# A new order of work on all engines, with two warm-up products behind the first weight product

## The diff under test

The lists of calls of ScalarE, VectorE, GpSimd and TensorE are put in a new order over the whole kernel; the list of loads stays. Of the instructions: the warm-up operand is a tile of zeros set by VectorE in place of the identity, with 10 products ahead of g0 (9 before) and 2 behind it (14 before). The halves of x_T have semaphores of their own. The products of y are split in high and mixed parts. The value bias bv is added where the attention output is copied, and the constant row that carried it (two products, one addition) goes. The attention output product is split by the half of the features. The core of the diff, with the orders cut to their beginning:

```diff
-        b1row, crow = rows2[:, 0], rows2[:, 1]
+        b1row, bo_row = rows2[:, 0], rows2[:, 1]
...
-                sp.dma_start(XT[0][:, d], x_t[0][:, d]).then_inc(xt_in[0], 16)
+                sp.dma_start(XT[0][:, d], x_t[0][:, d]).then_inc(xt0_in[d], 16)
             sp.dma_start(stv0, wv0).then_inc(wv0_in, 16)
             sp.dma_start(adj_n[:, :, :], adj).then_inc(adj_in, 16)
-            sp.dma_start(XT[1], x_t[1]).then_inc(xt_in[1], 16)
+            sp.dma_start(XT[1], x_t[1]).then_inc(xt1_in, 16)
...
             constants()
+            w4_sum()
+            w3_sum()
             degree_roots()
-            w4_sum()
+            w3_less_w4()
+            w1_low()
             squares(0, 0)
             squares(0, 1)
             all_squares(0)
             row_norms(0)
-            w3_sum()
-            w3_less_w4()
+            direct_low("wk")
             rstd_of(0, 0, 0)
             rstd_of(0, 0, 1)
+            x1_norm(0, 0)
             w5_sum()
...
-                act.wait_ge(xt_in[b], 16 * (2 - b))
+                act.wait_ge(xt0_in[d] if b == 0 else xt1_in, 16)
...
             def adj_low_sum(c):
                 act.wait_ge(adjT_l, 2)
+                if c == 0:
+                    act.wait_ge(deg_s, NT)
...
-                copy(OT[b][:, H, gr, cq], ps[:, out_bank(m), cq]).then_inc(ot_h, 1)
-
+                nc.scalar.activation(OT[b][:, H, gr, cq], ps[:, out_bank(m), cq], ACT.Identity,
+                                     bias=cols[:, BV, gr:gr + 1]).then_inc(ot_h, 1)
...
+            row_sum(0)
+            row_sum(1)
             xT_hi(0, 0)
             xT_hi(0, 1)
+            row_sum(2)
             g0_hi()
+            adjacency(0)
             wv0_hi()
             xT_hi(1, 0)
+            adjacency(1)
+            row_sum(3)
             y_hi(0, 0)
-            y_hi(0, 1)
             xT_hi(1, 1)
             values_hi(0, 0)
-            row_sum(0)
-            row_sum(1)
+            y_hi(0, 1)
             values_hi(0, 1)
-            row_sum(2)
-            row_sum(3)
             rel_hi(0, 0)
             rel_hi(0, 1)
+            w1_hi()
             rel_squares(0, 0)
+            y_hi(1, 0)
             rel_squares(0, 1)
-            y_hi(1, 0)
+            gate_weights("w4")
             y_hi(1, 1)
-            adjacency(0)
-            gate_weights("w4")
-            adjacency(1)
-            w1_hi()
+            gate_weights("wd")
             adj_low_sum(0)
+            direct_hi("wk")
             adj_low_sum(1)
             centred_squares(0, 0, 0)
             centred_squares(0, 0, 1)
+            rel_hi(1, 0)
             x1s_hi(0, 0)
-            rel_hi(1, 0)
-            gate_weights("wd")
+            x1s_hi(0, 1)
             values_hi(1, 0)
+            gate_weights("u3")
             rel_hi(1, 1)
-            x1s_hi(0, 1)
+            t_hi(0, 0)
+            rel_squares(1, 0)
+            t_hi(0, 1)
             values_hi(1, 1)
-            gate_weights("u3")
-            rel_squares(1, 0)
+            direct_hi("wv")
+            gate_weights("w5")
...
-                TT(OT[b][:, L, gr, cq], ps[:, out_bank(m), cq], f32(OT[b][:, H, gr, cq]), ALU.subtract).then_inc(ot_l, 1)
+                STT(OT[b][:, L, gr, cq], ps[:, out_bank(m), cq], cols[:, BV, gr:gr + 1], f32(OT[b][:, H, gr, cq]),
+                    ALU.add, ALU.subtract).then_inc(ot_l, 1)
...
+            warm_operand()
             xT_lo(0, 0)
+            xT_lo(0, 1)
             g0_lo()
-            xT_lo(0, 1)
             wv0_lo()
+            degrees()
             y_lo(0, 0)
+            bias_columns()
             y_lo(0, 1)
+            adjacency_low(0)
+            degree_roots()
             xT_lo(1, 0)
             xT_lo(1, 1)
             values_lo(0, 0)
             values_lo(0, 1)
-            degrees()
             rel_of(0, 0)
-            degree_roots()
             rel_of(0, 1)
             rel_lo(0, 0)
             rel_lo(0, 1)
+            adjacency_low(1)
             y_lo(1, 0)
             y_lo(1, 1)
-            adjacency_low(0)
+            gate_weights("w4")
             squares_copy(0)
...
             def busy(times):
                 for _ in range(times):
-                    mm(ps[:, CROW_BANK, 0:P], ident[:, :], ident[:, :], start=True, stop=True)
+                    mm(ps[:, WARM_BANK, 0:P], warm, warm, start=True, stop=True)
 
             def g0():
+                pe.wait_ge(consts, 4)
                 pe.wait_ge(w0_in, 16)
                 for d in range(DT):
                     for e in range(DT):
@@ -1549,16 +1548,21 @@
                 ins.then_inc(g0_ps, 1)
 
             def y_high(b, d):
-                w = W["g0"]
                 if d == 0 and b == 0:
-                    pe.wait_ge(setup_l, 1)
+                    pe.wait_ge(setup_h, 1)
                 if d == 0 and b == 1:
                     pe.wait_ge(va_l[0], 2)
                 pe.wait_ge(xT_h[b], d + 1)
                 for q in range(DT):
                     c = slice(q * P, (q + 1) * P)
-                    mm(ps[:, 4 * b + 2 + q, :], w[:, H, d, c], HTS[b][:, H, d], start=d == 0, stop=False)
-                    mm(ps[:, 4 * b + 2 + q, :], w[:, L, d, c], HTS[b][:, H, d], start=False, stop=False)
+                    mm(ps[:, 4 * b + 2 + q, :], W["g0"][:, H, d, c], HTS[b][:, H, d], start=d == 0, stop=False)
+
+            def y_mixed(b, d):
+                if d == 0 and b == 0:
+                    pe.wait_ge(setup_l, 1)
+                for q in range(DT):
+                    c = slice(q * P, (q + 1) * P)
+                    mm(ps[:, 4 * b + 2 + q, :], W["g0"][:, L, d, c], HTS[b][:, H, d], start=False, stop=False)
 
...
-            def const_row():
-                pe.wait_ge(bv_r, 1)
-                pe.wait_ge(w3_in, 16 * 2)
-                pe.wait_ge(tile_l[0], T_AT + 2)
-                for d in range(DT):
-                    ins = mm(ps[:, CROW_BANK, 0:D], bvb[:, d, :], sto[:, d, :], start=d == 0, stop=d == DT - 1)
-                ins.then_inc(crow_ps, 1)
-
...
-            def attn_out(b, c):
-                pe.wait_ge(ot_l, 4 * b + 3 + c)
-                if b == 0 and c == 1:
+            def attn_out(b, c, d):
+                pe.wait_ge(ot_l, 4 * b + 2 * d + c + 1)
+                if b == 0 and c == 1 and d == 0:
                     pe.wait_ge(x4a[0], 1)
-                if b == 1:
+                if b == 1 and d == 0:
                     pe.wait_ge(ttr, 2 * ALL)
-                natural_tiles(rows_out(b, c), OT[b], W["wo"], c, yo_ps[b])
-
-            pe.wait_ge(consts, 4)
-            busy(9)
+                tiles = rows_out(b, c)
+                for u in range(2):
+                    rows = slice((2 * c + u) * P, (2 * c + u + 1) * P)
+                    ins = mm3(tiles[:, u], OT[b][:, H, d, rows], OT[b][:, L, d, rows], W["wo"][:, H, d], W["wo"][:, L, d],
+                              d == 0 and (u == 0 or b == c == 1), d == DT - 1, True)
+                    if d == DT - 1:
+                        ins.then_inc(yo_ps[b], 1)
+
+            pe.wait_ge(warm_set, 1)
+            busy(10)
             g0()
-            busy(14)
+            busy(2)
             y_high(0, 0)
             y_high(0, 1)
+            y_mixed(0, 0)
+            y_mixed(0, 1)
             y_low(0, 0)
+            values_0(0, 0)
             y_low(0, 1)
-            values_0(0, 0)
             values_0(0, 1)
             gram(0, 0)
+            gram(0, 2)
             gram(0, 1)
-            gram(0, 2)
             gram(0, 3)
             y_high(1, 0)
             y_high(1, 1)
+            y_mixed(1, 0)
+            y_mixed(1, 1)
             y_low(1, 0)
+            y_low(1, 1)
             o_of(0, 0)
             o_of(0, 1)
-            y_low(1, 1)
             o_of(0, 2)
+            o_of(0, 3)
             squares(0)
-            o_of(0, 3)
             gram(1, 0)
+            flag()
             gram(1, 1)
-            flag()
             gram(1, 2)
             gram(1, 3)
+            lo_words = flag_value()
             values_0(1, 0)
+            t_of(0)
             values_0(1, 1)
-            lo_words = flag_value()
-            t_of(0)
+            o1_of(0, 0)
+            o1_of(0, 1)
             o_of(1, 0)
             o_of(1, 1)
-            o1_of(0, 0)
-            o1_of(0, 1)
```

More of the change, by code:

```diff
@@ L298, in store @@
                 for tiles in (half(0), half(1)) if b == 0 else (half(0), slice(2, 3), slice(3, 4)):
-                    sp.wait_ge(x4_r[b], tiles.stop)
+                    if b == 0 and tiles.start == 0:
+                        sp.wait_ge(x4_gp, 1)
+                    else:
+                        sp.wait_ge(x4_r[b], tiles.stop - (2 if b == 0 else 0))
                     settle(sp)
@@ L695, in _ @@
             first_h(0, 1)
-            centred_squares(0, 1, 1)
+            centred_squares(0, 1, 0)
             a_hi(0, 0, 0)
             a_hi(0, 0, 1)
+            centred_squares(0, 1, 1)
             x1s_hi(1, 0)
             x1s_hi(1, 1)
+            r_tanh(0, 0, 0)
```

(265 more changed lines are left out.)

458 lines of the change are left out of this document (185 added, 273 removed).

## What the kernel has to compute

```python
def _L0_gnn_ref(x, adj, Wq, Wk, Wv):
    q, k, v = x @ Wq.T, x @ Wk.T, x @ Wv.T
    rel = adj.T[None] * einsum('bnd,bmd->bnm', q, k)
    rel = rel / norm(rel, axis=2, keepdims=True)
    return einsum('bnm,bmd->bnd', rel, v)

def _L1_gnn_ref(x, adj, weight, bias):
    deg_inv_sqrt = where(adj.sum(1) > 0, rsqrt(adj.sum(1)), 0)
    return (adj * deg_inv_sqrt[:, None] * deg_inv_sqrt[None]) @ (x @ weight) + bias

def _L2_gnn_ref(x, in_mat, out_mat, ...):          # both matrices are adj
    h = x
    for _ in range(3):
        av = concatenate([in_mat @ h, out_mat @ h], -1)
        z = sigmoid(lin(av, w3) + lin(h, u3)); r = sigmoid(lin(av, w4) + lin(h, u3))
        h = (1 - z) * h + z * tanh(lin(av, w5) + lin(r * h, u5))
    return h

def _L3_gnn_ref(x, adj, Wq, bq, Wk, bk, Wv, bv, Wo, bo):   # 8 heads of 32
    scores = q @ k.T / sqrt(32) + (1 - adj) * -1e9
    return (softmax(scores) @ v) @ Wo + bo

x = layernorm(x + L0(x)); x = layernorm(x + L1(x)); x = layernorm(x + L2(x)); return layernorm(x + L3(x))
```

## The kernel as it stood

| | |
|---|---|
| time, median of 3 | 287.58 us (286.33 to 290.39) |
| the profiled execution's own time and span | 285.6 us (cores 283.6 to 285.6) |
| mean granted TensorE clock, core medians of the dies | 0.984 and 0.986 |
| TensorE busy | 269.7 us (94%) |
| VectorE busy | 214.5 us (75%) |
| ScalarE busy | 161.5 us (57%) |
| GpSimd busy | 109.9 us (38%) |
| chain that ended last | TensorE 78%, VectorE 9%, ScalarE 5%, issue 3%, DMA 2% |

### One profiled run, no edit

The page is one execution under the profiler, slowest core; times in us unless marked ns, Lnnn a source line. Parts: engine busy times, 40 slices in busy tenths (PEclk is TensorE's granted clock), DMA queues, the critical chain, the costliest instruction groups (busy, mean ns, idle before and its releaser), DMA issues.

```text
span 285.6 us, 4799 instructions; the slowest of 8 cores (283.6 to 285.6 us)
## 1 busy us (share of the span) xinstructions
PE 269.7 (94%) x1644; PEld 216.4 (76%) x1644; DVE 214.5 (75%) x512; ACT 161.5 (57%) x347; POOL 109.9 (38%) x137
## 2 busy tenths in 40 slices
PE   6999999889999999999999999998999999999990
PEld 6988877778888888887888877785777787666770
DVE  0376889979577649793375948989999969998774
ACT  1276876175347361472423612539898979998510
POOL 1015699825720057000000002005685555876631
PEclk9999999989999999999999999999899999999996
DMA  6999200000000000000000000058931743810022
GB/s 174 282 339 303 101 21 0 2 0 0 0 2 1 0 3 0 0 0 2 0 0 2 0 0 0 2 119 191 201 81 36 168 94 84 184 32 3 0 76 73
DMA packets 7944, 18.41 MB, mean 64 GB/s; under 512 B 1520, under 2 KB 1776, under 8 KB 7664
## 3 DMA queue, kind: packets, MB, share of 16 engines
q1 hardware_dynamic: 7920, 18.10, 24.5%
HBM read 8.66 MB, written 1.05 MB: 34 GB/s over the span
## 4 chain that ended last, share of the span: by engine, by line
PE 78%; DVE 9%; ACT 5%; issue 3%; DMA 2%; POOL 1%; POOLq 0%; DVEq 0%
PE ps L1496 15%; PE ps L1498 14%; PE ps L1497 14%; PE ps L1755 10%; PE ps L1519 9%; PE ps L1772 5%; PE ps L1743 5%; DMA sc<-in_w 2%; ACT sc L632 1%; DVE ra L1007 1%; PE ps L1692 1%; PE ps L1541 1%; DVE fa L1002 1%; PE ps L1547 1%; ACT fa L577 1%
## 5 line engine op out<-in xcount | busy, mean ns | idle before, releaser
L405 POOL TENSOR_SCALAR sc<-sc,rsum 128x512 f32<-128x512 f32 x64 | 43.4, 698 | 23.9 <-DVE rsum L1137 23.8
L344 POOL TENSOR_TENSOR rstd<-veps,mhalf 128x2 f32<-128x2 f32 x16 | 12.0, 753 | 103.5 <-DVE veps L1096 88.4
L632 ACT ACTIVATE sc<-sc,nmax 128x512 f32<-128x512 f32 x64 | 45.9, 721 | 0.9 <-DVE nmax L1131 0.8
L1131 DVE CUSTOM_DVE_ANT_0 sc<-ps,mask 128x512 f32<-128x512 f32 x64 | 42.0, 683 | 1.0 <-issue 0.4
L1755 PE MATMUL ps<-ident,sc 128*128 128x128 f32 x256 | 36.1, 280 | 0.7 <-ACT fa L639 0.6
L1755 PEld LDWEIGHTS ps<-ident,sc 128*128 128x128 f32 x256 | 29.5, 143 | 9.1 <-POOL sc L405 3.6
L987 DVE TENSOR_TENSOR ra<-ps,ra 128x512 fp32r<-128x512 f32 x20 | 13.6, 689 | 27.1 <-ACT ra L555 27.0
L1519 PE MATMUL ps<-adjT,ra 128*128 128x512 f32 x128 | 31.6, 399 | 0.6 <-DVE ra L1045 0.5
L1519 PEld LDWEIGHTS ps<-adjT,ra 128*128 128x128 f32 x128 | 23.7, 188 | 6.9 <-DVE ra L1045 1.0
L555 ACT CAST ra<-ps 128x512 fp32r<-128x512 f32 x20 | 11.5, 585 | 25.1 <-PE ps L1519 24.2
L1496 PE MATMUL ps<-ra 128*128 128x256 f32 (+2 forms) x56 | 19.3, 363 | 1.2 <-DVE nmax L1131 0.9
(11 more groups left out here) (197 smaller groups left out, 694.6 us busy)
## 6 DMA issues: line engine op xcount, KB each, us to landing
ra<-ra SPq DMA_DIRECT2D x32, 128.0 KB, 2.4
adjT<-ra SPq DMA_DIRECT2D x32, 128.0 KB, 2.4
sc<-in_w_T SPq DMA_DIRECT2D x3, 512.0 KB, 13.9
adj_n<-in_adj SPq DMA_DIRECT2D x1, 1024.0 KB, 9.9
fa<-in_x SPq DMA_DIRECT2D x2, 512.0 KB, 15.9
mask<-in_adj_T SPq DMA_DIRECT2D x1, 1024.0 KB, 17.8
mask<-in_qkv SPq DMA_DIRECT2D x1, 768.0 KB, 4.5
out<-xn SPq DMA_DIRECT2D x3, 256.0 KB, 2.0
```

What stands on the lines that cost most here:

```text
L405: pool.tensor_scalar(SC[:, s % RING], SC[:, s % RING], rsum[:, s:s + 1], 1.0, ALU.mult, ALU.mult).then_inc(nrm, 1)
L632: nc.scalar.activation(SC[:, s % RING], SC[:, s % RING], ACT.Exp, bias=nmax[:, s:s + 1], scale=-1.0, accum_out=esum[:, s:s + 1]).then_inc( ...
L1131: nc.vector.tensor_tensor_reduce(out=SC[:, s % RING], in0=ps[:, scores_of(g) + u], in1=mask[:, 2 * pair + u], scale=-1.0, scalar=3.0e38, o ...
```

## Measured

Run time went up by 4.2%.

The kernel after takes 300.19 us (median of 4 runs, 299.12 to 300.96) against 287.64 us before (median of 4). The ratio is 1.0423, with a 95% interval of 1.0365 to 1.0481: 4.2% slower, 12.6 us. The profiled execution has a span of 297.6 us, and the mean granted clock is 0.953 and 0.944 on the two dies, where it was 0.984 and 0.986. In some executions, whatever the kernel, the cores of one die show a lower clock and the time is longer; the ratios leave such executions out, the medians hold them.

A forecast was written before the change was run, and what follows sets the result against it. The prediction took the start to be bound by what reaches TensorE through ScalarE, which would wait for adj and adj_T. Its sum was 287.6 + 14.4 (late gram products) + 1 (restarts) - 5 (taken back) = 298 us, range 293 to 304.

The forecast's parts named there:

- The direction: Whole kernel: slower by over 2% at chance 0.91, within 2% at 0.07, faster by over 2% at 0.02.
- the main cause: Start: in-order ScalarE waits for late adj and adj_T, moving the gram products about 14.4 us later.
- The landing times: Start: adj lands at 12.5 us and adj_T at 24.3 us, 9.9 and 17.8 us after issue.
- the start of the gram products: After the y casts: near 30.8 us in place of 16.45 us, about 14.4 us later.
- One premise: Start, before the change: the kernel is bound by what reaches TensorE through ScalarE; gram products need both y casts.
- two or fourteen warm-up products make no difference here: Behind g0: two warm-up products end near 8.2 us; with two or fourteen, TensorE would wait for ScalarE.
- what comes back: Later stages: 5 us taken back in all; the strongest contrary case had 11 us, giving 292 us.
- better overlap: Between 32 and 60 us, where TensorE idles 2.6 us at mean granted clock 0.94; part of the 5 us.
- work that goes: The constant row, which the change removes; part of the 5 us taken back.
- restarts: TensorE restarting at a lower clock after waits of 7 us and more: about 1 us lost.
- gaps near 200 us: TensorE gaps near 200 us: a source of gain within the 5 us, given no size of its own.
- the split attention output: Attention output product, split by the change: a gain within the 5 us, given no size of its own.

## Review

### Why the prediction was right

**The direction, the size and the main cause held.** The forecast was 298 us, in 293 to 304, and the kernel took 300.19 us against 287.64. The cause of the loss is ScalarE's order. ScalarE takes its list in order, and the change put row sums of adj ahead of the x casts and an adjacency cast (of adj_T) ahead of the wv0 cast, though both matrices land late. With the four row sums and the two adjacency casts alone moved in the kernel before, the time was 303.46 us (ratio 1.0567). With every call on a late load put back in the kernel after, and a few neighbours of these calls with them, it was 287.41 us (ratio 1.0006). The casts of the x halves ran at 12.88 us, directly behind two row sums, where they ran at 7.35 us before. By the Trainium skill, "TensorE: Matmul & The Clock Gate", section "Architectural detail: the array is 16× 32×32, not 1× 128×128", ScalarE's queue is strictly first in, first out; the trace agrees.

**The landing times and the start of the gram products held, in part by luck.** I took 12.5 and 24.3 us for the landing of adj and adj_T from the kernel before, and 30.8 us for the gram products. Measured were 11.6, 23.0 and 31.05 us. The loads landed earlier than I had it, and the path from the adjacency cast to the gram products took 8.0 us and not 6.5, and the two errors cancelled. The half clock of TensorE behind its second wait (0.56 granted from 25.4 to 31.0 us) is part of that: with unused products in both waits, at 0.70, the path took 7.35 us. The rest was not traced.

**One premise did not hold, and it cost the forecast nothing.** I had the start bound by what comes through ScalarE, before the change as well. Before, TensorE worked without a gap from 8.4 to 15.1 us (6.70 of 6.70 us busy), and from its values products straight into the gram products at 16.45 us. Only with the new order does it wait for what comes through ScalarE, 6.8 and 5.7 us.

**That two or fourteen warm-up products make no difference here held in the main.** With fourteen behind g0 in place of two the kernel took 299.39 us, a gain of 0.7% by the ratios that the runs neither show nor exclude. With 28 and 30 unused products in both waits it took 300.44 us, where the granted clock was 1.00 from 15.1 to 25.4 us. The second says most: the clock in that stretch is not what costs, since the next step waits for adj_T anyway.

**The step that was mis-sized is what comes back.** I set 5 us of better overlap and of work that goes against 1 us for restarts, 4 us net. The delay of 14.6 us at the gram products arrived as 12.6 us, 2.0 us net. In the profiled executions the stretch from the first gram product to the last gather product (the products with adj_T in layers 1 and 2) is 4.2 us shorter than before, and all behind it is 1.6 us longer. The late start is not what gives the 4.2 us: with ScalarE's six calls alone moved in the kernel before, that stretch was as long as before (153.75 us against 153.45), and 16.2 us arrived at the end. That gain needs the new later orders and instructions, which gave 2.1 us there with every late call put back. Of the 1 us for restarts the runs show 0.7 us, at the second wait. Between the first and the last gather TensorE's own idle time fell from 2.8 us (128.20 - 125.40) to 1.4 us (122.20 - 120.84). The constant row, which is gone, had held TensorE for 1.3 us with the wait ahead of it (0.53 us, and 0.79 us to the start of the next product). The rest I have not traced.

I named gaps near 200 us as a source of gain. The gaps did go, 1.8 us between 186 and 226 us before and none after, but there the change loses more to the clock: TensorE has a granted 0.68 from 202 to 218 us, an estimated 5.1 us lost, where before 0.82 in 194 to 202 us and 0.97 in the 8 us behind make 1.7. The stretch from the first to the last transpose of the probabilities grew from 72.6 to 77.3 us, and the tail behind it shrank by 3.1. That is in part work that moved from one to the other, such as the split attention output, so what the split is worth by itself is not shown; together the two are 1.6 us longer.

**The start had one cause in three parts, of which one hides the next.** With ScalarE's row sums alone at the front, and all other late calls put back, the loss was about 6.4 us (295.12 us on a chip where before took 288.48). With row sums and adjacency casts put back and the rest of the change kept, the time was still 293.24 us. The w1 and wk casts then waited 3.3 and 3.4 us for their loads, and TensorE 5.8 us for a product that needs the sums around the wk cast. Putting those casts back too, with GpSimd's sums, gave 287.41 us; casts and sums were not put back apart. The parts do not add up to separate shares of 12.6 us, since in the kernel after the w1 cast, behind the wait for adj_T, finds its load already there, and the wk cast waits 2.4 us in place of 3.4.

### What to carry to other kernels

In an engine that works in order, the first call on a load that has not landed holds everything behind it, so write the landing time of each load beside the list before moving anything forward. Put a long delay back one layer at a time, because a second early call shows only once the first is gone. Filling TensorE's waits with unused products bought nothing here, where the wait was for data and another wait followed (300.44 us against 300.19); where none followed, with the row sums alone at the front, the half clock behind the wait cost an estimated 2.1 us.

### What the runs showed of the hardware that was not expected

TensorE's clock fell while it was busy without a gap. In the kernel after it came out of 128-row products and ran the first score products, which use 32 rows (32*128), one behind the other from 201.45 us. Its timeline:

```profile
202.01 0.39 PE L1496 MATMUL ps<-ra 32*128 32x512 f32 x1
...
204.45 0.61 PE L1495 MATMUL ps<-ra 32*128 32x512 f32 x1
...
208.16 0.63 PE L1495 MATMUL ps<-ra,W_wk 128*128 128x512 f32 x1
```

A product took 0.39 us before and 0.63 us behind, at granted 0.50 (204.5 to 209.0 us), and the lower level also held for the 128-row products that came next. The kernel after with all late calls put back shows the same from 191 us (0.50 in 191 to 194 us, 0.56 in 194 to 202), and so do the other four kernels with the new later orders, each at a granted 0.50 for 8 us somewhere between 198 and 214 us with TensorE busy throughout. All six issue the first seven scores in one run. Before, value products of 128 rows stood between the third and the fourth of them:

```profile
194.00:202.00 8.00, 6.85 (x33) 0.82 0.91 195
```

The clock fell there too, but later and behind gaps: it was 1.00 from 193.8 to 197.0 us, 0.85 in the next 3 us and 0.69 in 200 to 204 us, behind waits of 0.94 and 0.21 us. The kernel before with ScalarE's new start alone, which has the old later orders, is at 1.00 up to 212 us and falls behind such gaps (0.84, 0.50 and 0.80 in the three 2 us stretches from 212 to 218 us). DMA traffic alone does not explain the fall, as that kernel has a DMA share of 0.90 and more from 206 to 210 us at a granted 1.00. That the 32-row run makes the clock fall is read from these traces and was not tried by a run of its own.
